# Layer 1's float32 matmuls at other steps of TensorE's order

### What is the reference?

```python
e = stack([tbl_0[ids[:, 0]], ..., tbl_31[ids[:, 31]]], axis=1)   # (512, 32, 32)
x0 = prev = e
for W in (filter_0, filter_1):          # (1, 1024, 128), (1, 4096, 128)
    z = einsum('bhd,bmd->bhmd', x0, prev).reshape(b, h * m, d)
    prev = relu(einsum('bpd,pn->bnd', z, W[0]))
    outs.append(prev)
z = sum(concatenate(outs, axis=1), axis=-1)          # (512, 256)
h = concatenate([z, dense_ctx], axis=1)
h = maximum(h @ W_top1 + b_top1, 0)
h = maximum(h @ W_top2 + b_top2, 0)
y = h @ W_top3
```

### What was edited?

Four constants change. The first four layer 1 matmuls stand before steps 9, 11, 13 and 15 instead of 7, 9, 11 and 13; the fifth stays before step 18. Nothing else is touched: the other engines' orders, buffers and waits are the same.

```diff
 AT_PRODUCT = [2, 5, 8]
-AT_LAYER1 = [7, 9, 11, 13, 18]
+AT_LAYER1 = [9, 11, 13, 15, 18]
 AT_HI5, AT_LO5, AT_HI, AT_LO, AT_Z1 = 10, 12, 20, 22, 23
```

### Where does the old version spend its time?

One profiled execution on the slowest core, in us unless ns is written; L12 is line 12 of the kernel. 1 busy time (PEld: TensorE's weight loads), 2 busy tenths in 40 slices (PEclk: granted clock), 3 DMA queues, 4 the chain that ended last, 5 costly groups with the idle time before them and its releaser, 6 DMA issues.

```text
span 890.1 us, 14040 instructions
## 1 busy us (share of the span) xinstructions
PE 863.9 (97%) x3574; PEld 653.4 (73%) x3574; DVE 781.5 (88%) x2346; ACT 664.5 (75%) x2224; POOL 694.2 (78%) x384
## 2 busy tenths in 40 slices
PE   4699999999999999999999999999999999999998
PEld 2477777777777777777777777777777777777784
DVE  7688999888989888899988888999888888988883
ACT  6477777778777877777787777778777777777783
POOL 6338999997678899998767999998776678666783
PEclk9999999999999999999999999999999999999999
DMA  7332233311233331223223122233211222322000
GB/s 208 80 91 63 75 82 83 79 37 52 71 78 81 83 79 43 56 68 80 78 78 78 50 49 72 79 83 80 78 52 41 64 77 77 78 78 64 14 1 0
DMA packets 49198, 61.42 MB, mean 69 GB/s; under 512 B 11589, under 2 KB 23649, under 8 KB 49122
## 3 DMA queue, kind: packets, MB, share of 16 engines
q1 hardware_dynamic: 45410, 58.66, 24.1%
q0 software_dynamic: 3712, 1.91, 1.5%
HBM read 56.46 MB, written 4.07 MB: 68 GB/s over the span
## 4 chain that ended last, share of the span: by engine, by line
PE 87%; DVE 8%; POOL 2%; issue 2%; ACT 1%; DMA 1%
PE y_ps L472 24%; PE y_ps L474 24%; PE y_ps L473 24%; PE cur_ps L400 13%; DVE scaled L827 4%; POOL rows L331 2%; PE cur_ps L403 1%; DVE z L668 1%; PE y_ps L515 1%; DVE z L720 1%; DVE cur_lo L687 1%; PE y_ps L432 0%; DVE z L706 0%; DVE wt_dp L697 0%; PE y_ps L498 0%
## 5 line engine op out<-in xcount | busy, mean ns | idle before, releaser
L635 ACT ACTIVATE scaled<-y_ps,x 128x128 f32<-128x128 f32 x2048 | 584.9, 375 | 166.0 <-PE y_ps L474 162.4
L827 DVE SCALAR_TENSOR_TENSOR scaled<-y_ps,x,scaled 128x128 f32<-128x128 f32 x2048 | 564.9, 345 | 81.8 <-PE y_ps L474 78.0
L357 POOL TENSOR_TENSOR scaled<-scaled 128x2048 f32<-128x2048 f32 (+2 forms) x192 | 531.6, 2769 | 121.5 <-DVE scaled L827 95.7
L472 PE MATMUL y_ps<-f_hi,cur_hi 128*128 128x512 f32 x1024 | 453.1, 442 | 2.5 <-DVE cur_lo L687 1.6
L474 PE MATMUL y_ps<-f_hi,cur_lo 128*128 128x512 f32 x1024 | 400.5, 391 | 0.0
L473 PE MATMUL y_ps<-f_lo,cur_hi 128*128 128x512 f32 x1024 | 400.2, 391 | 0.0
L472 PEld LDWEIGHTS y_ps<-f_hi,cur_hi 128*128 128x128 f32 x1024 | 192.4, 188 | 72.7 <-DVE scaled L827 32.7
L473 PEld LDWEIGHTS y_ps<-f_lo,cur_hi 128*128 128x128 f32 x1024 | 192.6, 188 | 64.5 <-issue 29.7
L474 PEld LDWEIGHTS y_ps<-f_hi,cur_lo 128*128 128x128 f32 x1024 | 192.3, 188 | 41.2
L400 PE MATMUL cur_ps<-z,f 128*128 128x512 f32 x256 | 131.8, 598 | 3.1 <-DVE z L668 2.6
L331 POOL DMA_INDIRECT rows<-tbl,ids_next x96 | 92.6, 965 | 27.1 <-issue 17.8
(11 more groups left out here) (85 smaller groups left out, 225.0 us busy)
## 6 DMA issues: line engine op xcount, KB each, us to landing
b_rows<-xt_dram SPq DMA_DIRECT2D x248, 128.0 KB, 2.6
a_rows<-xt_dram SPq DMA_DIRECT2D x124, 64.0 KB, 1.9
b_rows<-xt_dram SPq DMA_DIRECT2D x124, 64.0 KB
xt_dram<-xt SPq DMA_DIRECT2D x62, 64.0 KB
rows<-tbl,ids_next POOLq DMA_INDIRECT x96
wt_sb<-wt SPq DMA_DIRECT2D x2, 512.0 KB, 4.1
scaled<-tbl SPq DMA_DIRECT2D x8, 112.0 KB
scaled<-tbl SPq DMA_DIRECT2D x4, 140.0 KB
```

The lines of the kernel that those rows point to most:

```text
L357: nc.gpsimd.tensor_tensor(t[:, :, 0:half, :], t[:, :, 0:half, :], t[:, :, n - half:n, :], ALU.add).then_inc(pool_chain, 1)
L472: nc.tensor.matmul(bank, hi, f1_hi[:, cols], start=True, stop=False)
L635: mul = nc.scalar.mul(scaled[:, (u % 2) * J + j, row + r, :], y_ps[step % YB][:, r, :], x[:, u, j, h:h + 1])
L827: nc.vector.scalar_tensor_tensor(a, y_ps[step % YB][:, r, :], x[:, u, j, h:h + 1], a, ALU.mult, ALU.add).then_inc(macs, 1)
```

### How fast was the old version?

| | before |
|---|---|
| time, median of 3 (lowest to highest) | 889.72 us (889.67 to 890.99) |
| the profiled execution, its time | 891.85 us |
| its span | 890.1 us |
| TensorE matmuls busy | 863.9 us (97%) |
| VectorE busy | 781.5 us (88%) |
| ScalarE busy | 664.5 us (75%) |
| GpSimd busy | 694.2 us (78%) |
| chain that ended last, TensorE's share | 87% |
| granted TensorE clock | full in every slice |

### What was expected?

The prediction took TensorE to bound the kernel, its matmuls busy 97% of the span. 889.7 us less 5.4 of waits removed plus 1.0 given back made 885.3 us, with a range of 883.3 to 888.3 us.

### Did it help?

About level: a run takes 0.25% less time than it did.

The changed kernel takes 887.68 us (median of 11 runs, 886.7 to 888.39), the kernel before on the same chips 889.81 us. The ratio is 0.9975, with a 95% interval of 0.9965 to 0.9984: 0.25% faster, 2.1 us. The forecast was 885.3 us, so the direction came and a little under half of the size; the measured time lies inside the stated range of 883.3 to 888.3 us, near its upper end. One of the 11 runs of the kernel before took 4964.08 us; without it their median would be 889.77 us. The two profiled executions lie further apart, 891.85 and 888.22 us: the one of before ran 2.0 us above its median, the one of after 0.5 us. What follows compares these two, and keeps to differences that can be placed in the trace.

A forecast was written before the change was run, and what follows sets the result against it.

The forecast's parts named there:

- TensorE sets the time: Whole kernel: TensorE's matmuls are busy 97% of the span at full clock, almost idle mid-kernel only before layer 1's first matmul.
- the booked idle time understates the loss, and that it is 5.4 us: Before layer 1's first matmul: 2.6 us booked, about 4.0 us lost in six units, 1.4 us in 18 late loads.
- two steps, about 1.4 us, suffice for the first product and that the later ones keep their margins: At layer 1: arriving about 1.4 us later finds the first product ready; the second product keeps the same margin.
- VectorE's banks are free: At steps 7 and 8, now earlier: VectorE's bank is free, since it finishes step 1's bank before the product.
- ScalarE's bank of step 2 is about 0.3 us late behind the permute, for some 1 us in all: In units with a permute: bank free at about 413.9, wanted at about 413.6; a few such waits take back about 1 us.
- the readers fall behind in every unit and the time ends at about 893 us: Without layer 1's pauses before steps 7 and 8, TensorE waits about 0.3 us for a bank in 31 units.
- the way to the other side: Strongest case for a slower kernel, about 893 us through bank waits; slower by over 0.2% had a chance of 0.06.

### Why the direction was right and the size was not

The change moved layer 1's first four float32 matmuls from before steps 7, 9, 11 and 13 to before steps 9, 11, 13 and 15. The main cause of the 2.1 us gained is that TensorE no longer arrives at layer 1's first matmul before VectorE's first product is there: it lost 6.1 us on that in the profiled execution before, and nothing after. Of this it gave back 3.6 us in new waits for PSUM banks, in three units, because VectorE's finish (the instruction at step 30 that adds GpSimd's sums, 128x512, into `z2`) was held by a GpSimd add: ahead of those units it took 2.78, 2.69 and 2.94 us, where 0.68 us is its time alone.

- **That TensorE sets the time, and that the one thing to win is the wait before layer 1's first matmul**: right. An undisturbed unit takes TensorE about 25.7 us in both kernels, and taking the wait away shortened the time.
- **That the booked idle time understates the loss, and that it is 5.4 us**: right, and a little low. Measured from start to start it was 6.1 us, in 18 units, and all of it went. The six units with booked idle time lost 3.9 us, as forecast (4.0). The rest was 2.1 us in 12 units, 0.03 to 0.35 us each, and not 0.08 us in each of 18 (1.4 us).
- **That two steps, about 1.4 us, suffice for the first product and that the later ones keep their margins**: right. No wait stands before any layer 1 matmul after. Even one step sufficed almost: with the first matmul alone before step 8, 0.7 us of the 6.1 were left.
- **That VectorE's banks are free, and that ScalarE's bank of step 2 is about 0.3 us late behind the permute, for some 1 us in all** ("A few such waits of 0.3 us take back about 1 us"): this step failed: the term was mis-sized, and with it the sum. The permute is ScalarE's copy of gathered rows into `x`, at step 1. The place of ScalarE's wait was right, before step 8, and it came in the three units with the large permute (128x768), but it was 0.7 us each, 2.1 us in all. That VectorE's banks are free was right for step 7 only: a second wait, for VectorE's bank of step 31, before step 5 in the same units, cost another 1.5 us. The give-back was 3.6 us and not 1.0. I took the permute's start from the kernel before and did not ask what it was waiting for. It waits for VectorE's step 31, that stands behind the finish, and the finish is held by a GpSimd add. Made faster, TensorE and VectorE come earlier against GpSimd, whose sums follow each other every 26.23 us in both kernels in the units ahead of unit 14, where it gathers (25.93 us of that remain with a finish that is not held); the finish there grew from 2.00 to 2.69 us.
- **What shows it**: with a finish that reads a PSUM tile instead of GpSimd's sums (and so leaves layer 2's sums out of the output) no finish took longer than 0.69 us, the waits at steps 5 and 8 were gone, and the changed kernel took 883.77 us; the kernel before with the same edit took 887.82 us. The change was worth 4.1 us then. With the permute moved from step 1 to step 3 in the changed kernel, only step 8's wait went, and the time was 885.77 us. With layer 1's first matmul alone moved, from before step 7 to before step 8, where its own pause hides the late bank, it was 885.7 us.
- **That the readers fall behind in every unit and the time ends at about 893 us**, the way to the other side: it did not come. Outside those three units nothing waits at step 8. (Its own terms, 31 times 0.3 us less the 5.4 us gained, add up to 893.6 us.)

By these numbers 6.1 less 3.6 is 2.5 us, for 2.1 us measured. How closely they agree says little: the profiled execution of before ran 2.0 us above its median, and how much of that lies in its 6.1 us is not known. Between the two profiled executions layer 2 as a whole differs by more than 2.5 us (826.2 and 822.6 us). Of the 1.1 us beyond it 0.7 us is at step 1 of three early units, where a long correction of the dense inputs on VectorE (2.65 us before in the worst case, 2.39 after) stands ahead of losses of 1.6 us before and 0.9 after. That correction has two SBUF inputs like the finish, and before all three of its instructions ended 0.54 or 0.55 us after the end of a GpSimd add, so the trace shows the same hold there. No run isolated its cost.

### What carries over to other kernels?

When the engine that sets the time has a wait, measure it from start to start and not by the booked idle time, and move the waiting instruction by the least that makes its input ready: one step gave 4.4 us here, two steps for all four gave 2.1, since the pause that they made had been hiding another engine's lag. Before counting such a lag from the old trace, follow it to its own releaser; if that is an engine with a slower pace (GpSimd here, where it gathers), speeding up the others can make the lag longer. Let a VectorE instruction that would meet a long GpSimd add read an input from PSUM, if the data can be there, or keep it away from such adds; no run here moved one. A held instruction is not shown as a wait but as a long one, so compare an instruction's longest duration with its median (2.94 and 0.68 us here).

### What did the runs show of the hardware?

A VectorE scalar_tensor_tensor of 128x512 float32 with both inputs in SBUF took 0.68 us alone and up to 2.94 us beside GpSimd's tensor_tensor; where it took more than 1 us it ended 0.55 or 0.56 us after the GpSimd instruction under way. A tensor_scalar of 128x512 float32 from SBUF to SBUF, with one input, took 0.42 us alone and up to 1.53 us beside that GpSimd add. GpSimd's own 128x512 add took 1.60 to 1.74 us where the end of a held VectorE instruction with two SBUF inputs fell into it, and 1.27 to 1.30 us where no held one did. With one input from PSUM the scalar_tensor_tensor took 0.676 to 0.683 us in all 28 units, beside the same adds. The layer 2 multiply-adds, with one input in PSUM too, went on beside the adds (16 of them in 4.33 us, ahead of the 2.69 us finish). What I had not expected is how much of it comes from drift: in units 10 to 13 of the changed kernel, GpSimd's 26.23 us per unit against TensorE's 25.7 us add about 0.55 us to the finish in each unit, and with the finish that reads PSUM GpSimd took 25.93 us.
